# Four transformer layers on eight cores: modulation rows by dense products, new places for early steps, and another rule for unread products

## The chip, the cores and the metric

The kernel runs as one program on the 8 cores of one Trainium2 chip, two dies of four cores each. Every core has five engines with a queue of instructions each: PE (TensorE, matrix products), DVE (VectorE), ACT (ScalarE), POOL (GpSimd) and SP (SyncE, which here only issues DMA transfers). Engines wait for each other on semaphores, and each works its queue in order. The metric is the device time of the slowest core in microseconds; lower is better.

## The reference

Two sequences of 512 tokens, 144 channels wide, go through four transformer layers. Each layer makes six vectors of 144 from a condition vector, two shifts, two scales and two gates, and uses them around an attention (16 heads of 9 channels) and an MLP (four times the width, GELU):

```
ada = silu(c) @ W_ada + b_ada
shift_msa, scale_msa, gate_msa, shift_mlp, scale_mlp, gate_mlp = split(ada, 6)
h = norm(x) * (1 + scale_msa) + shift_msa
x = x + gate_msa * attention(h)
h = norm(x) * (1 + scale_mlp) + shift_mlp
x = x + gate_mlp * mlp(h)
```

Layer 0 is this. Layer 1 uses an RMS norm with a gain, normalizes queries and keys and takes tanh of the gates. Layer 2 has an MLP of four experts, of which each token takes two. Layer 3 normalizes queries and keys again.

## The kernel before

Each core computes one sequence (four tiles of 128 tokens) through layers 0 to 2, and in layer 3 only its own tile of queries. No core talks to another.

The work is cut into steps, named by kind, layer, tile and so on. `var`, `xn`, `xT` are the norm and the transposed, modulated activations; `qkv` and `qkv_tail` the projections; `turn_k`, `spread_*`, `rows_k` and `rows_q` bring keys and queries into the rows that the score products read (`rows_q` and `rows_k` by DMA transfers that SP issues, three for each tile); `max_early`, `max_late` and `max` are score products on PE (line 884) whose maximum DVE takes (line 1250); `max_rows` turns the maxima on PE, ACT copies them, and SP moves them by DMA (`mx_moving`, line 787) under the queries; `exp` is the score product again, now the other way round and with the maximum in it (line 904), whose exponential ACT takes (line 1065); `pv*` the product with the values (line 921); `out_copy`, `turn_*`, `oT`, `proj` finish the attention; `fc1_*`, `inner`, `outer`, `fc2*` and `add` are the MLP. For two tiles of queries in layers 0 to 2 and the one of layer 3 the scores come in two parts, over the first keys (SOON) and the rest (LATE).

`plan()` sets the order. It lays the steps on five engines by a table of durations (`PARTS`), and where several could go next on an engine it takes the one with the longest way to the end, corrected by a number for each kind (`HEAD_START`). `INPUTS_AT` says from when a step's inputs are there. PSUM is used as banks that a step takes and an engine frees: two for the maxima (`MAXB`, freed by DVE), two for `exp` and projections (`KEYB`, freed by ACT), one each named `ACTB`, `DVEB`, `WIDE`.

The modulation is made per layer by four steps. A `mods` step makes two vectors, a shift and a scale, as columns: sixteen products of one column each, with blocks of the weights as the stationary side (lines 846 and 847, `ps<-sT,ada` and `ps<-sT,ada_tail`). A `gate` step makes a gate as a row of 144 columns that is the same on all 128 partitions, with the broadcast condition `sB` as the stationary side (`ps<-ada,sB`). The weights come by DMA (line 727, `ada<-in_ada`) a layer at a time.

**Unread products.** `turn_on` (line 827) issues products of 512 columns whose result nobody reads, to keep PE at work. Their number ahead of a step is the time for which the plan has PE idle before that step, divided by `TURN_US`, at most eight. They stand behind the wait for the step's bank and ahead of the wait for its input:

```
def turned_bank(kinds, bank, read, *step):
    n = use(kinds, *step)
    if n >= 2:
        pe.wait_ge(read, n - 1)
    turn_on(step, bank + n % 2)
```

## Time and profile before

| what | value |
|---|---|
| time, 3 runs | 470.32 us median (466.84 to 471.53) |
| the profiled execution | 468.86 us, of which the slowest core's span 467.1 us |
| spans of the eight cores | 457.5 to 467.1 us |
| mean granted PE clock of the cores | 0.935 to 0.957 |
| PE busy on the slowest core | 406.6 us (87%), 4346 instructions |
| DVE, ACT, POOL busy | 313.6, 257.7, 87.1 us |

The page is of the slowest core, core 5. A granted clock of 1.0 is 2.4 GHz and 0.5 is 1.2 GHz, and rows show no other level; a value in between is a mean over a stretch with both. A core's time at 1.2 GHz in a stretch is therefore twice what the clock lacks to 1, times the stretch. Matmuls overlap in the records, so a group's time runs from the first one's start to the last one's end.

### The profile page before, as it was taken

The page shows a single profiled execution, that of the slowest core. Times are in us where ns is not written, and L with a number is a line of the kernel's source. Part 1 is how long each engine was busy: PE and PEld are TensorE (multiplying, and loading weights), DVE is VectorE, ACT ScalarE, POOL GpSimd, SP SyncE. Part 2 cuts the span into 40 slices and gives each one's busy share as a digit, 9 for nine tenths or more (in the row PEclk, how much of TensorE's full clock was granted, in tenths as well). Part 3 has the DMA queues.
Part 4 walks back from the last instruction along what each step waited for, and adds up shares of the span by engine and source line. Part 5 has one row for each costly group of instructions (what it writes and reads, how often), then busy time and mean ns, then how long its engine had stood idle before and what let it go on. Part 6 is the DMA issues. An engine that isn't in the chain of part 4 may idle for free.

```text
span 467.1 us, 11437 instructions; the slowest of 8 cores (457.5 to 467.1 us)
## 1 busy us (share of the span) xinstructions
PE 406.6 (87%) x4346; PEld 302.3 (65%) x4346; DVE 313.6 (67%) x853; ACT 257.7 (55%) x609; POOL 87.1 (19%) x110
## 2 busy tenths in 40 slices
PE   7887999999978699989997799987899988797865
PEld 4645666777855466657675575767678886684534
DVE  7572788677468667877734778876867566666631
ACT  6542676666734363646775466735577655443631
POOL 2470000000685440000021100000000522202000
PEclk9965799999998897999999999998999999997997
DMA  6131041060021601000011211000000011110000
GB/s 159 39 109 43 2 136 38 2 236 6 8 82 32 184 10 31 3 2 2 2 30 46 64 41 32 2 2 1 2 1 2 2 30 30 30 31 0 2 1 6
DMA packets 11787, 17.29 MB, mean 37 GB/s; under 512 B 2060, under 2 KB 10553, under 8 KB 11586
## 3 DMA queue, kind: packets, MB, share of 16 engines
q1 hardware_dynamic: 11735, 16.58, 12.1%
q8 instruction: 35, 0.57, 0.5%
q14 instruction: 17, 0.14, 0.1%
HBM read 8.64 MB, written 0.07 MB: 19 GB/s over the span
## 4 chain that ended last, share of the span: by engine, by line
PE 57%; DVE 15%; ACT 9%; issue 7%; DMA 4%; POOL 4%; SPq 2%; ACTq 0%; DVEq 0%; POOLq 0%
PE ps L846 9%; PE ps L921 9%; PE ps L847 9%; PE ps L884 9%; PE ps L904 8%; PE ps L984 7%; DVE mx L1250 3%; POOL hrstd L1491 3%; ACT probs L1065 3%; DMA q_rows<-mx_moving 3%; DVE hid L1367 3%; PE ps L827 2%; DMA k_rows<-k_flat 1%; PE ps L842 1%; ACT hT_tail L1089 1%
## 5 line engine op out<-in xcount | busy, mean ns | idle before, releaser
L1250 DVE TENSOR_REDUCE mx<-ps 128x2 f32<-128x512 f32 (+3 forms) x212 | 136.5, 674 | 44.1 <-PE ps L884 43.0
L1065 ACT ACTIVATE probs<-ps 128x512 f32<-128x512 f32 x208 | 114.5, 590 | 42.9 <-PE ps L904 42.0
L884 PE MATMUL ps<-k_rows,q_rows 128*128 128x256 bf16 (+4 forms) x320 | 80.4, 330 | 7.6 <-DVE mx L1250 4.0
L904 PE MATMUL ps<-q_rows,k_rows 128*128 128x128 bf16 x832 | 76.7, 231 | 7.1 <-DMA q_rows<-mx_moving 4.1
L904 PEld LDWEIGHTS ps<-q_rows,k_rows 128*128 128x128 bf16 x832 | 58.2, 104 | 26.9 <-ACT probs L1065 10.5
L1486 POOL TENSOR_TENSOR rstd<-mv,half 128x1 f32<-128x1 f32 x29 | 16.0, 551 | 297.3 <-DVE mv L1314 229.6
L921 PE MATMUL ps<-probs,v_unit 128*32 128x128 f32 x1664 | 63.2, 281 | 0.3
L1367 DVE SCALAR_TENSOR_TENSOR hid<-hid,hid_x 128x640 f32<-128x640 f32 x50 | 41.0, 826 | 26.1 <-ACT hid L1117 21.1
L846 PE MATMUL ps<-hT,main 128*128 128x128 f32 x250 | 50.4, 284 | 2.9 <-ACT hT_tail L1089 2.1
L921 PEld LDWEIGHTS ps<-probs,v_unit 128*32 128x32 f32 x1664 | 41.2, 110 | 12.7 <-issue 5.8
L847 PE MATMUL ps<-hT_tail,tail 128*128 128x128 f32 x250 | 48.9, 278 | 0.0
L884 PEld LDWEIGHTS ps<-k_rows,q_rows 128*128 128x128 bf16 (+1 forms) x320 | 26.8, 103 | 30.0 <-DVE mx L1250 15.7
L984 PE MATMUL ps<-main,hid 128*128 128x144 f32 x250 | 38.8, 301 | 8.4 <-DVE hid L1367 8.2
L1491 POOL TENSOR_TENSOR hrstd<-hvar,half 128x16 f32<-128x16 f32 x13 | 37.7, 2901 | 30.5 <-DVE hvar L1394 29.9
L846 PEld LDWEIGHTS ps<-hT,main 128*128 128x128 f32 x250 | 39.3, 196 | 6.3 <-ACT hT_tail L1089 3.3
L984 PEld LDWEIGHTS ps<-main,hid 128*128 128x128 f32 x250 | 34.1, 198 | 12.6 <-DVE hid L1367 7.7
L847 PEld LDWEIGHTS ps<-hT_tail,tail 128*128 128x128 f32 x250 | 38.7, 196 | 0.0
L827 PE MATMUL ps<-identb 128*128 128x512 bf16 x71 | 23.7, 411 | 12.7 <-DVE mx L1250 6.8
L1116 ACT ACTIVATE hid_x<-ps 128x512 f32<-128x512 f32 x25 | 14.9, 596 | 27.2 <-PE ps L847 27.2
L1087 ACT ACTIVATE hT<-ps,mod 128x128 f32<-128x128 f32 x29 | 13.3, 460 | 25.3 <-PE ps L843 25.3
L1122 ACT ACTIVATE hid<-hid 128x640 f32<-128x640 f32 x25 | 18.4, 734 | 12.5 <-DVE hid L1367 12.3
L846 PE MATMUL ps<-main,hT 128*128 128x144 f32 (+2 forms) x72 | 20.5, 369 | 2.4 <-ACT hT_tail L1089 2.3
(170 smaller groups left out, 539.9 us busy)
## 6 DMA issues: line engine op xcount, KB each, us to landing
q_rows<-q_flat SPq DMA_DIRECT2D x39, 108.0 KB
k_rows<-k_flat SPq DMA_DIRECT2D x30, 108.0 KB
main<-in_main SPq DMA_DIRECT2D x1, 2666.0 KB, 11.3
main<-in_main SPq DMA_DIRECT2D x3, 720.0 KB, 6.9
ada<-in_ada SPq DMA_DIRECT2D x3, 432.0 KB
main<-in_main SPq DMA_DIRECT2D x4, 216.0 KB
q_rows<-mx_moving SPq DMA_DIRECT2D x40, 4.0 KB
ada<-in_ada SPq DMA_DIRECT2D x1, 288.0 KB
```

The source lines that it names most:

```text
L827: pe.matmul(ps[:, bank], identb[:], identb[:].unsqueeze(1).broadcast_to([P, NT, P]), start=True, stop=True)
L846: pe.matmul(o, lhs, rhs, start=True, stop=False)
L847: return pe.matmul(o, lhs_tail, rhs_tail, start=False, stop=True)
L884: last = pe.matmul(bank[:, i * width:(i + 1) * width], q_rows[0:rows, t, first_head + i], k_rows[l % 2][0:rows, kts[0]:kts[-1] + 1, first_ ...
L904: last = pe.matmul(bank[:, i * P:(i + 1) * P], k_rows[l % 2][:, kt, g * G + i], q_rows[:, t, g * G + i], start=True, stop=True)
L921: last = pe.matmul(ps[OC * i:OC * (i + 1), OUTB, g * P:(g + 1) * P], v_unit[l % 2][:, kt, g * G + i, :], probs[:, slot, i, :], start=(kt = ...
L984: last = pe.matmul(ps[:, DVEB, 0:C], hid[:, hidden_buffer(l, t, e), c, :], w["w2"][:, e, c, :], start=(c == 0), stop=(c == FC - 1))
L1065: act.activation(flat(probs[:, n % RING]), ps[:, KEYB + bank % 2], ACT.Exp).then_inc(key_read, 1)
L1122: act.activation(m, m, ACT.Tanh, scale=2 * GELU_SCALE).then_inc(hid_tanh, 1)
L1250: dve.tensor_reduce(mx[:, t, part, first_head:first_head + count], scores, AX.X, ALU.max).then_inc(max_read, 1)
L1367: dve.scalar_tensor_tensor(out=m, in0=m, scalar=1.0, in1=flat(hid_x[:, b]), op0=ALU.add, op1=ALU.mult).then_inc(hid_inner if kind == "inne ...
L1491: signal(pool.tensor_tensor(hrstd[:, heads], hvar[:, heads], half[:].broadcast_to([P, H]), ALU.pow), k_rstd if kind == "head_var" else q_r ...
```

## The change

It has four parts.

1. Except for `mods` and the first gate of layer 0, which come first, the two vectors of a `mods` step and the gate that belongs to them are made by one `ada` step: two products (four instructions) of 432 columns with `sB` as the stationary side, so that all three come out as rows. ACT copies two of them to SBUF and the third as the gate; POOL multiplies the two by an identity matrix (128x256 and 16x32); DVE sums each row of that, which gives the vectors as columns again. Seven `mods` and seven `gate` steps become seven `ada` steps.
2. Places. `INPUTS_AT` holds the modulation of layer 1 back to 60 and of layer 2 to 100; the queries of tiles 2 and 3 of layer 0 go to their rows only after the maxima of tile 1; the planner's numbers for kinds are new. `scale_gains` (four small DVE operations) and the clearing of `v_unit0` move away from the start of DVE's queue, the latter to POOL.
3. Unread products: the divisor is 0.25 where the plan has few columns within 3.4 of the step on either side, and 0.5 elsewhere, in place of 0.45. In the whole program 131 stand in place of 71, of which 27 in place of 14 stand ahead of score products for maxima, 32 in place of 11 ahead of `xT`, and 5 as before ahead of `fc1`.
4. What waits for `mods` and `gate` now waits for `ada`.

```diff
-TURN_US = 0.45
+TURN_US = {True: 0.25, False: 0.5}
 MOST_TURNS = 8
+NEAR_US = 3.4
+FEW_COLUMNS = 3600
...
+    "mods": (("PE", 2.0), ("DVE", 0.6)), "gate": (("PE", 0.55), ("ACT", 0.3)), "ada": (("PE", 1.5), ("ACT", 0.8), ("POOL", 1.5), ("DVE", 0.85)),
...
+             ("var", 0, 3, 0): 8.4, ("ada", 0, 1): 12.0, ("gate", 0, 0): 12.0, ("ada", 1, 0): 60.0, ("ada", 2, 0): 100.0}
 HEAD_START = {
-    "rows_q": -7, "spread_d": 3, "spread_a": -11, "turn_k": 3, "split_q": -15, "heads_q": -30, "mods": -12, "gate": 39,
+    "rows_q": -7, "spread_d": -5, "spread_a": -10, "turn_k": 3, "split_q": -15, "heads_q": -30, "mods": 4, "gate": 23,
...
+COLUMNS = {
+    "max": 512, "max_early": 512, "max_late": 384, "max_rows": 128, "exp": 512, "pv": 2048, "pv_early": 1024,
...
+    for t in range(PARTED[0], NT):
+        also((("rows_q", 0, t), "SP"), last(("max_rows", 0, PARTED[0] - 1, SOON, NH2 - 1)))
...
+    turns = {}
+    for at, step in begun:
+        near = sum(COLUMNS[s[0]] for when, s in begun if abs(when - at) < NEAR_US)
+        turns[step] = min(MOST_TURNS, int(idle[step] / TURN_US[near < 2 * FEW_COLUMNS]))
...
-                for _ in range(min(MOST_TURNS, int(idle[step] / TURN_US))):
+                for _ in range(turns_before[step]):
...
+                if kind == "ada":
+                    pe.wait_ge(silu_ready, 2)
+                    pe.wait_ge(ada_in[l], 48)
+                    cols = slice(ADA[2 * step[2]] * C, (GATES[step[2]] + 1) * C)
+                    take(ACT_BANK, act_read, *step)
+                    two(ps[:, ACTB, 0:3 * C], sB[:, 0], sB[0:ONE + 1, 1], ada[l][:, cols],
+                        ada_tail[l][:, cols]).then_inc(ada_psum, 1)
...
+                    act.activation(mod_rows[:].rearrange("p s c -> p (s c)"), ps[:, ACTB, 0:2 * C],
+                                   ACT.Copy).then_inc(mods_copied, 1)
+                    act.activation(gate[:, l, i], ps[:, ACTB, 2 * C:3 * C],
...
+                    dve.wait_ge(mods_picked, n + 1)
+                    for m, r, picks in ((mod, P, mod_picks[:]), (mod_tail, TAIL, mod_tail_picks[0:TAIL])):
+                        link(dve.tensor_reduce(m[0:r, l, 2 * g:scale + 1], picks, AX.X, ALU.add))
...
-                link(dve.memset(v_unit[0][:], 0.0))
...
+                        last = pool.tensor_tensor(picks, mod_rows[0:r, :, c0:c0 + r],
+                                                  ident[0:r, 0:r].unsqueeze(1).broadcast_to([r, 2, r]), ALU.mult)
```

PE in layer 0, from the second half of the first tile's maxima on, before (L884 is a score product for a maximum, L892 the turning of maxima, L1019 a key spread, L904 an exp product, L846 and L847 on `sT,ada` a `mods` step and on `ada,sB` a gate; the last two rows are the first gate of layer 1):

```order
L884 MATMUL ps<-k_rows,q_rows 128x256 x2
L1019 MATMUL ps<-k_flat,spread 96x512 x2
L846 MATMUL ps<-sT,ada 128x1
L847 MATMUL ps<-sT,ada_tail 128x1
L846 MATMUL ps<-sT,ada 16x1
L847 MATMUL ps<-sT,ada_tail 16x1
...
L892 MATMUL ps<-identb,mx_parts 16x128
L1019 MATMUL ps<-k_flat,spread 96x512
L884 MATMUL ps<-k_rows,q_rows 128x256 x2
L904 MATMUL ps<-q_rows,k_rows 128x128 x8
L846 MATMUL ps<-ada,sB 128x144
L847 MATMUL ps<-ada_tail,sB 128x144
```

The same place now (L925 is the score product, L933 the turning, L1060 the spread, L945 the exp product, L962 the product with the values, L880 and L881 the modulation):

```order
L925 MATMUL ps<-k_rows,q_rows 128x256 x2
L1060 MATMUL ps<-k_flat,spread 96x512
L880 MATMUL ps<-ada,sB 128x432
L881 MATMUL ps<-ada_tail,sB 128x432
L925 MATMUL ps<-k_rows,q_rows 128x256 x4
L1049 MATMUL ps<-identb,parts 108x128 x4
L933 MATMUL ps<-identb,mx_parts 16x128
L925 MATMUL ps<-k_rows,q_rows 128x256 x8
L933 MATMUL ps<-identb,mx_parts 16x128
L945 MATMUL ps<-q_rows,k_rows 128x128 x4
```

The sixteen one-column products and the first gate of layer 1 are gone from between the maxima and the first exps, and the 432 columns of layer 0's second modulation stand ahead of the first turning.

SP in layer 0 before (L772 brings queries to their rows, L787 the maxima under them, L727 to L729 are the modulation weights of layer 1, L732 its projection weights):

```order
L780 DMA k_rows<-k_flat 27x4x512 x3
L772 DMA q_rows<-q_flat 27x4x512 x12
L787 DMA q_rows<-mx_moving 2x8x128 x2
L727 DMA ada<-in_ada 128x864
L728 DMA ada_tail<-in_ada_tail 16x864
L729 DMA ada_tail<-in_ada_tail 1x864
L787 DMA q_rows<-mx_moving 2x8x128 x2
L732 DMA main<-in_main 128x432
```

And now (L805, L820, L760 to L762 and L765 in the same parts):

```order
L805 DMA q_rows<-q_flat 27x4x512 x6
L820 DMA q_rows<-mx_moving 2x8x128 x2
L760 DMA ada<-in_ada 128x864
L761 DMA ada_tail<-in_ada_tail 16x864
L762 DMA ada_tail<-in_ada_tail 1x864
L820 DMA q_rows<-mx_moving 2x8x128 x2
L765 DMA main<-in_main 128x432
L767 DMA tail<-in_tail 16x1152
L768 DMA tail<-in_tail 1x1152
L805 DMA q_rows<-q_flat 27x4x512 x6
L820 DMA q_rows<-mx_moving 2x8x128 x2
```

Six of the twelve query transfers moved behind four transfers of maxima and the loads of layer 1's first weights, and ahead of the first maxima of the LATE part.

PE in layer 1, from the last maxima of tile 0's LATE part on, before: a gate and a `mods` step of layer 3 stand between score products.

```order
L846 MATMUL ps<-ada,sB 128x144
L847 MATMUL ps<-ada_tail,sB 128x144
L884 MATMUL ps<-k_rows,q_rows 128x256 x4
L846 MATMUL ps<-sT,ada 128x1
L847 MATMUL ps<-sT,ada_tail 128x1
L846 MATMUL ps<-sT,ada 16x1
L847 MATMUL ps<-sT,ada_tail 16x1
...
L892 MATMUL ps<-identb,mx_parts 16x128
L884 MATMUL ps<-k_rows,q_rows 128x256 x4
L904 MATMUL ps<-q_rows,k_rows 128x128 x8
```

And now (L861 are unread products):

```order
L925 MATMUL ps<-k_rows,q_rows 128x256 x4
L861 MATMUL ps<-identb 128x512 x2
L925 MATMUL ps<-k_rows,q_rows 128x256 x2
L861 MATMUL ps<-identb 128x512
...
L933 MATMUL ps<-identb,mx_parts 16x128
L861 MATMUL ps<-identb 128x512 x4
L925 MATMUL ps<-k_rows,q_rows 128x256 x2
...
L945 MATMUL ps<-q_rows,k_rows 128x128 x8
```

The modulation has gone to other places, and nine unread products stand ahead of the maxima of tile 1.

## Rows read from the trace of the kernel before

**Rows 1.** Spans and granted clock by core: core, span, mean clock.

```profile
core 5: 467.1 us, clock 0.935
core 6: 457.5 us, clock 0.957
```

**Rows 2.** The page: its first line, and the clock in 40 slices of the span.

```profile
span 467.1 us, 11437 instructions; the slowest of 8 cores (457.5 to 467.1 us)
...
PEclk9965799999998897999999999998999999997997
```

**Rows 3.** Stages of core 5: stretch, its length, busy time of each engine, clock, DMA.

```profile
32.00:36.00 4.00, 4.00 (x14) 2.61 (x14) 1.35 (x2) 1.18 (x3) 3.37 (x12) 0.50 0.27 78
...
40.00:44.00 4.00, 1.26 (x10) 0.92 (x8) 1.29 (x2) 1.09 (x2) 0.00 (x0) 0.50 0.43 126
```

**Rows 4.** The stage 28 to 52 us by core, core 5 ahead of core 6.

```profile
28.00:52.00 24.00, 20.05 (x123) 13.83 (x122) 11.12 (x25) 6.49 (x15) 7.25 (x14) 0.51 0.17 50
...
28.00:52.00 24.00, 19.68 (x173) 13.39 (x173) 13.39 (x30) 8.20 (x19) 6.37 (x14) 0.72 0.17 50
```

**Rows 5.** Timelines: first score product and first attention copy, core 5, then core 6.

```profile
26.55 0.39 PE L884 MATMUL ps<-k_rows,q_rows 128*128 128x256 bf16 x2 [1.35 <-DVE k_rows L1446]
...
54.71 0.60 ACT L1072 ACTIVATE attn_t<-ps 128x512 f32<-128x512 f32 x1 [0.98 <-PE ps L921]
...
25.64 0.39 PE L884 MATMUL ps<-k_rows,q_rows 128*128 128x256 bf16 x2 [1.35 <-DVE k_rows L1446]
...
51.06 0.60 ACT L1072 ACTIVATE attn_t<-ps 128x512 f32<-128x512 f32 x1 [0.86 <-PE ps L921]
```

**Rows 6.** Timeline of core 5, 27 to 45 us: start, duration, instruction [idle before].

```profile
27.82 4.89 SPq L772 DMA_DIRECT2D q_rows<-q_flat  x6
...
40.20 1.06 PE L904 MATMUL ps<-q_rows,k_rows 128*128 128x128 bf16 x8
...
40.41 0.47 SPq L727 DMA_DIRECT2D ada<-in_ada  x1
...
44.56 0.82 PE L846 MATMUL ps<-ada,sB 128*128 128x144 f32 x2 [3.30 <-issue]
```

**Rows 7.** Timeline of PE: a projection, a gate, first and last of a `mods` step.

```profile
16.18 0.65 PE L846 MATMUL ps<-main,hT 128*128 128x288 f32 x2
...
16.67 0.65 PE L847 MATMUL ps<-tail,hT_tail 128*128 128x288 f32 x2
...
177.02 0.48 PE L846 MATMUL ps<-ada,sB 128*128 128x144 f32 x2 [0.18 <-ACT mx_moving L1056]
177.44 0.51 PE L847 MATMUL ps<-ada_tail,sB 17*128 17x144 f32 x2
...
178.32 0.28 PE L846 MATMUL ps<-sT,ada 128*128 128x1 f32 x2
...
179.85 0.20 PE L847 MATMUL ps<-sT,ada_tail 17*16 17x1 f32 x2
```

**Rows 8.** The stage 178 to 190 us of core 5.

```profile
178.00:190.00 12.00, 11.59 (x107) 8.08 (x105) 7.70 (x21) 5.02 (x12) 0.00 (x0) 0.72 0.09 27
```

**Rows 9.** Timeline of PE: unread products (L827) and the step behind them.

```profile
423.06 0.88 PE L827 MATMUL ps<-identb 128*128 128x512 bf16 x3 [2.04 <-DVE mx L1250]
...
423.74 0.85 PE L884 MATMUL ps<-k_rows,q_rows 128*128 128x384 bf16 x2
...
450.68 1.46 PE L827 MATMUL ps<-identb 128*128 128x512 bf16 x6
...
453.42 0.33 PE L842 MATMUL ps<-ident,xn 128*128 128x128 f32 x1 [1.28 <-DVE xn L1328]
```

**Rows 10.** Timeline of PE: a wait in layer 1.

```profile
161.03 0.58 PE L904 MATMUL ps<-q_rows,k_rows 128*128 128x128 bf16 x4 [3.42 <-DMA q_rows<-mx_moving]
```

**Rows 11.** Timeline of POOL: first and last clearing for later layers.

```profile
26.86 3.72 POOL L1469 MEMSET tail<- 128x1216 f32 x2
...
35.92 0.10 POOL L1479 MEMSET earlier<- 128x4 f32 x1
```

More of the change, by code:

```diff
@@ L154 @@
 PARTS = {
-    "mods": (("PE", 2.0), ("DVE", 0.6)), "gate": (("PE", 0.55), ("ACT", 0.3)),
+    "mods": (("PE", 2.0), ("DVE", 0.6)), "gate": (("PE", 0.55), ("ACT", 0.3)), "ada": (("PE", 1.5), ("ACT", 0.8), ("POOL", 1.5), ("DVE", 0.85)),
     "var": (("DVE", 0.75), ("POOL", 0.6)), "xn": (("DVE", 0.35),), "xT": (("PE", 0.27), ("ACT", 0.8)),
@@ L196 @@
 HELD = {
-    "ACTB": (1, {"oT": "ACT", "xT": "ACT", "fc1_last": "ACT", "max_rows": "ACT", "gate": "ACT"}),
+    "ACTB": (1, {"oT": "ACT", "xT": "ACT", "fc1_last": "ACT", "max_rows": "ACT", "gate": "ACT", "ada": "ACT"}),
     "DVEB": (1, {"turn_out": "DVE", "turn_early": "DVE", "turn_late": "DVE",
@@ L205, with mods_made, gate_made @@
 IN_TURN = {"max": "DVE", "max_early": "DVE", "max_late": "DVE", "rows_k": "DVE", "turn_k": "DVE", "spread_d": "DVE",
-           "exp": "ACT", "rows_q": "ACT", "spread_a": "ACT", "qkv": "ACT", "qkv_side": "ACT", "var": "POOL", "head_var": "POOL", "head_rstd_q": "POOL"}
+           "exp": "ACT", "rows_q": "ACT", "spread_a": "ACT", "qkv": "ACT", "qkv_side": "ACT", "var": "POOL", "head_var": "POOL", "head_rstd_q": "POOL", "ada": "POOL"}
+def mods_made(l, i):
+    return ("ada" if l or i else "mods", l, i)
+def gate_made(l, i):
+    return ("ada" if l or i else "gate", l, i), "ACT"
 def weighted(t, part, l):
@@ L251, in norm @@
         put(xT, (xn, "DVE"))
-        also((xT, "ACT"), last(("mods", l, i)))
+        also((xT, "ACT"), last(mods_made(l, i)))
         return last(xT)
@@ L292, in chain_post @@
         put(("oT", l, t), last(turning(l, t, LATE)), following("proj", (("proj", l, t), "PE")))
-        w = put(("proj", l, t), last(("oT", l, t)), last(("gate", l, 0)), following("add", last(("add", l, t))))
+        w = put(("proj", l, t), last(("oT", l, t)), gate_made(l, 0), following("add", last(("add", l, t))))
         w = norm(l, t, 1, w)
@@ L310, in chain_post @@
                 also((("fc2_a", *s), "PE"), (("fc2", l, t, e - 1), "DVE"))
-        return put(("add", l, t), last_fc2, last(("gate", l, 1)))
+        return put(("add", l, t), last_fc2, gate_made(l, 1))
     start = ("turn_k", 0, NT - 1)
-    put(("load", LAST), *[(("fc2", 0, t, 0), "PE") for t in range(NT)], *[(("mods", 0, i), "PE") for i in range(2)],
-        *[(("gate", 0, g), "PE") for g in range(2)])
+    put(("load", LAST), *[(("fc2", 0, t, 0), "PE") for t in range(NT)], (("mods", 0, 0), "PE"), (("gate", 0, 0), "PE"), (("ada", 0, 1), "PE"))
     for l in range(LAYERS):
         ready = ("load", LAST) if l == LAST else start
-        for i in range(2):
-            put(("mods", l, i), following("mods", last(("mods", l, i))), last(ready) if l or i else None)
-        for g in range(2):
-            put(("gate", l, g), following("gates", last(("gate", l, g))), last(ready))
+        if l == 0:
+            put(("mods", 0, 0))
+            put(("gate", 0, 0), last(ready))
+        for i in range(2) if l else [1]:
+            put(("ada", l, i), following("ada", last(("ada", l, i))), last(ready))
     for t in range(NT):
         chain_pre(0, t, None)
+    also((("ada", RMS, 0), "DVE"), (("share", 0, 0), "DVE"))
+    for t in range(PARTED[0], NT):
+        also((("rows_q", 0, t), "SP"), last(("max_rows", 0, PARTED[0] - 1, SOON, NH2 - 1)))
     for l in range(LAYERS):
@@ L443, in plan @@
                 idle[best[0]] = now - free_at[e]
+                begun.append((now, best[0]))
             took = length[best]
@@ L498, in build @@
 def build(nc, a, out):
-    order, idle = plan()
+    order, turns_before = plan()
     place_of = number(order)
@@ L795, in _ @@
                     sp.wait_ge(mlp_psum, max(no("fc2", 0, t, 0) for t in range(NT)) + 1)
-                    sp.wait_ge(mods_psum, max(no("mods", 0, i) for i in range(2)) + 1)
-                    sp.wait_ge(gates_psum, max(no("gate", 0, g) for g in range(2)) + 1)
+                    sp.wait_ge(mods_psum, 1)
+                    sp.wait_ge(gates_psum, 1)
+                    sp.wait_ge(ada_psum, no("ada", 0, 1) + 1)
                     load_ada(l)
@@ L857, in _ @@
                     pe.wait_ge(silu_ready, 1)
-                    pe.wait_ge(ada_first if (l, step[2]) == (0, 0) else ada_in[l], 48)
+                    pe.wait_ge(ada_first, 48)
                     take(DVE_BANK, dve_read, *step)
@@ L1084, in _ @@
                     shift, scale = (SHIFT2, SCALE2) if i else (SHIFT1, SCALE1)
-                    act.wait_ge(mods_ready, no("mods", l, i) + 1)
+                    if l or i:
+                        act.wait_ge(mods_summed, no("ada", l, i) + 1)
+                    else:
+                        act.wait_ge(mods_ready, 1)
                     act.wait_ge(xT_psum, no(*step) + 1)
```

66 lines of the change are left out of this document (48 added, 18 removed).

## The prediction, on record before the changed kernel ran

> **What bounds the kernel now.** I read the list of cores first, then the page's slices, then stages of a few microseconds, then the timeline inside them. The cores run the same program on data of the same shapes, and yet the slowest needs 467.1 us and the fastest 457.5 [rows 1]. The slower has the lower clock. A core at clock c spends 2 x (1 - c) of its span at 1.2 GHz: core 5 60.7 us (0.13 x 467.1), core 6 39.3 us (0.086 x 457.5). So 21.4 us more at half clock go with 9.6 us more of span: 0.45 us for each.
>
> The slices [rows 2] show where: a pit in the third and fourth slice, a smaller one near 180 us, single slices at 0.7 to 0.8 later. The pit, 28 to 52 us, has clock 0.51 on core 5 (2 x 0.49 x 24 = 23.5 us at half) and 0.72 on core 6 (13.4 us) [rows 4]. From the first score product to the first attention copy core 5 needs 28.16 us and core 6 25.42 [rows 5]: 2.74 us for 10.1, or 0.27 each. This is less than 0.45 because DVE's maxima pace the pit beside PE. My price of half clock is therefore 0.27 to 0.45.
>
> Inside the pit a reader is to see two different things. From 32 to 36 us PE is busy for 4.00 of 4 at 0.50; from 40 to 44 it is busy for 1.26, also at 0.50 [rows 3]. In the second stretch PE waits: the first exps begin at 40.20, the weights of layer 1's modulation are issued only at 40.41, behind the query transfers on SP, and the gate that reads them starts at 44.56 after 3.30 us of idling [rows 6]. That gate stands ahead of other work on a queue in order, so all of layer 0 waits for a vector wanted a layer later.
>
> **The change, part by part.** The sum is made against the profiled execution, 468.86 us (span 467.1, 1.8 around it), which lies 0.3% below the median of 470.32.
>
> *The early pit.* (a) Nothing of layer 1's modulation is left there: -3.3 us of wait [rows 6]. (b) PE's work in the pit was three gates of 0.93 us (177.02 to 177.95) and a `mods` step of 1.73 (178.32 to 180.05) [rows 7], 4.5 together. One gate and one `ada` step remain. No row shows 432 columns; the nearest, four instructions with 288, take 1.14 us (16.18 to 17.32) [rows 7]. The lower bound is that; 1.5 times that, 1.7, is the upper; I take 1.5. So 0.93 + 1.5 = 2.4, and -2.1. (c) The clock: at 0.27, the whole 23.5 us would be worth 6.3. More columns stand close together there now, with the sixteen one-column products gone, but core 6, which had no different order, kept 13.4 us at half. I take 2.6, about what core 6 has ahead of core 5. Together **-8.0**. The best end is -3.3 - 2.1 - 6.3 = -11.7. The bad end comes from SP: six query transfers (0.81 us each, 4.89 together [rows 6]) now stand ahead of the first LATE maxima. What was moved ahead of them gains as much as what is behind loses, so I take nothing, but if the exps come to wait for all 4.9 while (a) and (c) fail, the pit is 2.8 longer.
>
> *The pit near 180 us.* 178 to 190 has clock 0.72 [rows 8], 6.7 us at half, worth 1.8 to 3.0. A gate and sixteen one-column products stood just there; nine products of 512 columns stand there instead. I take **-2.4**, bounds 0 and -3.0.
>
> *The other six modulation steps.* They took 6 x (0.93 + 1.73) = 16 us of PE, and take 6 x 1.5 = 9. They could stand in waits, and few things wait for them, so I take a quarter of the 7: **-1.5**, bounds 0 and -7.
>
> *Half clock elsewhere.* 60.7 - 23.5 - 6.7 = 30.5 us remain, at 0.45 worth 13.7. Products were added ahead of `xT` and maxima for this. I take **-2.5**, bounds 0 and -13.7; the kernel before had 71 such products, also ahead of idle places, and has these 30.5 us in spite of them.
>
> *Sixty more unread products.* One takes 0.24 us at full clock (six in 1.46 [rows 9]), so 14.4 us in all. Whether they cost depends on what they stand before. At 450.68 six end at 452.14, and the step behind still waits 1.28 us for DVE: hidden [rows 9]. At 423.06 three follow a wait of 2.04 us for DVE to free the bank, and the score product that was ready stands behind them: paid [rows 9]. This second kind grew from 14 to 27, so 13 x 0.24 = 3.1 on the path where DVE has nothing left in hand; the 21 more ahead of `xT` are of the first kind. **+3.0**, bounds 0 and 14.4, or 28.8 at half clock.
>
> *The `ada` step's other engines.* ACT copies three vectors instead of one, POOL multiplies, DVE sums. Modulation of layers 1 to 3 is made long before it is read, and POOL is busy 87 us in all, so these are covered; without that cover each step would add its chain of hops. The exception is layer 0's second: its POOL products stand behind clearings that run to 36.0 us [rows 11], and DVE's queue, in order, would wait there in the pit, with the maxima behind it. Between 0 and 3 us; I take **+0.5**, since the sum stands some way down DVE's queue. At the start, clearing `v_unit0` leaves DVE (under -0.8) and a few unread products are added (under +0.9): nothing.
>
> Untouched: PE's 3.42 us wait at 161 us for a transfer of maxima [rows 10], behind the load of layer 3 on the same queue.
>
> Sum: -8.0 - 2.4 - 1.5 - 2.5 + 3.0 + 0.5 = -10.9, so **458.0 us**. The likeliest case's own range is 450 (early pit at its best, -3.7, and another 4 of clock elsewhere) to 464 (half the clock gains missing, products at twice their price).
>
> **What else could happen.**
>
> *The clock does not come back.* In rows 3 PE is busy throughout and has the low clock all the same, so closing gaps may not raise it. Then (a), (b) and the quarter remain, -6.9; the 13 paid products cost 4.6, half of them at half clock; +0.5. Result -1.8: 467. For it: core 6 has 13.4 us at half in the same order. Against: its clock did return, with 173 PE records where core 5 had 123 in the same 24 us [rows 4].
>
> *The low clock is only the aftermath of waits.* Then the part of the pit from 44.56 on, 7.4 us, returns at 0.27 to 0.45, and nothing of the busy stretch before: about -2.7 on top of the last case, 464. The Trainium skill ("TensorE: Matmul & The Clock Gate", section "What's actually happening") says that the clock follows how busy the engine has recently been. By that rule a PE kept busy has its full clock, and unread products in busy places buy nothing. The trace disagrees where PE is 4.00 of 4 busy at 0.50 [rows 3].
>
> *All of it returns.* Both pits at their best, -11.7 and -3.0, half of the 13.7 elsewhere, -1.5 for the modulation, products hidden: -23.1, 446. Core 6 is faster by 9.6 with 21.4 us fewer at half, so it takes twice that step.
>
> *Slower: the unread products are paid.* They stand behind the bank wait and ahead of ready work, and a planner's idle time is not the chip's. If half the sixty come on the path at 1.2 GHz, 30 x 0.48 = 14.4: 468.9 - 6.9 + 14.4 + 0.5 = 477. It decides from 11.1 us of paid products on (46 at full clock, 23 at half, with no clock gained), which makes 1% more than before. For it: 423.74 [rows 9], and that most sit near DVE-paced maxima. Against: PE in such places waits up to 2 us for each bank, which a product of 0.24 mostly shortens.
>
> *The change does not do what it says* in one respect: the modulation held back to 60 may meet an equally late load. But it is issued earlier now on SP and wanted later, so I fold this into the second of these cases.
>
> **How the numbers follow.** Forecast 66%; no clock 13%; aftermath only 4%; all returns 8%; slower 9%. A measurement of this kernel tells about 1% from no change. Below 465.6 (1% under the median) lie the first, the third and the fourth: 0.78. Within 1% lies the second: 0.13. Above lies the last: 0.09. The range, 449 to 468, holds the forecast's own range, 464 and 467, and leaves out nearly all of 446 and all of 477, with small tails of the first: some 2 in 10.
>
> **What will show it.** Right on the early pit: no PE wait of 3 us between the first exps and the next maxima; from first score product to first attention copy 19 to 22 us on the slowest core instead of 28.16. Right on clock: stage 28 to 52 well over 0.51, 178 to 190 over 0.72, mean clocks of 0.95 or more on all cores. Right on `ada`: four instructions in about 1.5 us, no wait behind them. Right on products: score products that follow them at once grow by a few microseconds in all, and most groups of L861 are followed by a wait for another engine. Wrong if DVE's idle time ahead of maxima grows by more than 5 us, if the exps wait for maxima of the LATE part behind the six query transfers, or if the time falls while half clock does not, since then my price of it was no price but a mark of something else.

## The result, and the profile after

The changed kernel takes 455.93 us (median of 4 runs, 455.35 to 457.39); the kernel before, on the same chip in turn with it, 469.84 (466.84 to 471.53). The ratio is 0.9715, 95% interval 0.966 to 0.9771. The forecast was 458.0 with 449 to 468. The profiled run took 455.84 against 468.86, 13.0 us less. Here and below, times are medians of all executions, while ratios and intervals leave out executions in which one die ran at a lower clock than usual.

| what | before | after |
|---|---|---|
| span of the slowest core | 467.1 us (core 5) | 454.1 us (core 0; core 5: 454.0) |
| spans of the eight cores | 457.5 to 467.1 | 447.5 to 454.1 |
| mean granted clock of the cores | 0.935 to 0.957 | 0.972 to 0.986 |

Core 5 is the one compared below, since its rows stand ahead of the prediction and it is 0.1 us from the slowest. List of cores after, and the page's clock in 40 slices (of core 0), which answer to [rows 1, 2]:

```profile
core 0: 454.1 us, clock 0.979
...
core 2: 447.5 us, clock 0.985
...
core 5: 454.0 us, clock 0.972
```

```profile
PEclk9998999989999999999999999979999999999998
```

The pit in the third and fourth slice is gone, and so is the one at 180 us; one slice of 7 is left, near 302 us. The same stages as in [rows 4, 8], core 5, after (PE busy, PEld, DVE, ACT, POOL, clock, DMA share, GB/s):

```profile
28.00:52.00 24.00, 20.81 (x249) 13.24 (x252) 20.82 (x40) 14.11 (x29) 8.88 (x17) 0.93 0.21 63
...
178.00:190.00 12.00, 11.91 (x183) 7.66 (x183) 11.26 (x33) 8.04 (x19) 0.00 (x0) 1.00 0.02 4
```

In 28 to 52 the clock is 0.93 where it was 0.51, twice as many instructions went through PE, and DVE is now busy for 20.82 of 24 us where it was for 11.12. On the eight cores the stage's clock is 0.86 to 1.00 after and was 0.50 to 0.72 before. To see where the 13 us went, I cut both spans at the same events: first score product, first attention copy, first exp of layers 1, 2 and 3, end. Before:

```profile
26.55:54.71 28.16, 24.01 (x179) 16.35 (x180) 14.73 (x32) 8.41 (x18) 8.61 (x16) 0.58 0.16 48
54.71:149.30 94.59, 86.24 (x1057) 65.00 (x1056) 70.12 (x198) 60.54 (x140) 25.55 (x21) 0.99 0.20 67
149.30:267.50 118.20, 103.87 (x1187) 74.64 (x1186) 78.12 (x208) 65.59 (x157) 18.62 (x27) 0.93 0.13 36
267.50:429.20 161.70, 143.92 (x1536) 114.88 (x1535) 116.76 (x316) 90.08 (x217) 20.73 (x21) 0.96 0.06 16
429.20:467.10 37.90, 27.84 (x295) 17.73 (x293) 15.52 (x44) 15.88 (x34) 3.22 (x2) 0.91 0.01 3
```

After:

```profile
26.83:44.70 17.87, 15.54 (x161) 9.78 (x160) 16.17 (x31) 9.64 (x22) 9.91 (x19) 0.90 0.14 41
44.70:143.40 98.70, 87.42 (x1000) 60.66 (x997) 70.48 (x198) 60.40 (x143) 29.73 (x29) 0.98 0.22 70
143.40:253.10 109.70, 99.10 (x1175) 68.51 (x1176) 80.16 (x211) 65.41 (x160) 20.85 (x32) 1.00 0.14 41
253.10:415.50 162.40, 144.97 (x1549) 116.05 (x1548) 116.79 (x317) 90.14 (x217) 20.76 (x21) 0.98 0.05 14
415.50:454.00 38.50, 29.62 (x304) 18.51 (x304) 15.41 (x43) 15.66 (x33) 3.13 (x2) 0.93 0.01 4
```

The second number is the length: -10.3 in the early pit, +4.1 from there to layer 1, -8.5 in layer 1 (clock 0.93 to 1.00), +0.7 and +0.6 behind it, and +0.3 ahead of the first score product. Together -13.1. What the +4.1 and the -8.5 are to each other is taken up behind the experiments.

### The profile page after: what moved, and what is told of

It is laid out like the page before. It is cut to its first block, busy times and chain, and to the rows that moved or that the text cites. A ratio compares the mean times of both kernels' runs of the same rounds, so it can differ in the third digit from the quotient of the medians.

```text
span 454.1 us, 11357 instructions; the slowest of 8 cores (447.5 to 454.1 us)
## 1 busy us (share of the span) xinstructions
PE 399.1 (88%) x4294; PEld 288.0 (63%) x4294; DVE 316.5 (70%) x851; ACT 258.2 (57%) x616; POOL 96.6 (21%) x126
## 4 chain that ended last, share of the span: by engine, by line
PE 62%; DVE 16%; ACT 8%; issue 6%; POOL 4%; DMA 3%; SPq 1%; ACTq 0%; DVEq 0%; POOLq 0%
PE ps L880 9%; PE ps L962 9%; PE ps L945 9%; PE ps L881 9%; PE ps L925 8%; PE ps L1025 7%; DVE mx L1310 5%; PE ps L861 4%; DMA q_rows<-mx_moving 3%; ACT probs L1115 3%; POOL hrstd L1563 2%; DVE hid L1427 2%; PE ps L972 2%; PE ps L876 1%; PE ps L1060 1%
## 5 line engine op out<-in xcount | busy, mean ns | idle before, releaser
L945 PE MATMUL ps<-q_rows,k_rows 128*128 128x128 bf16 x832 | 74.7, 222 | 9.2 <-ACT probs L1115 4.0
L925 PE MATMUL ps<-k_rows,q_rows 128*128 128x256 bf16 (+4 forms) x320 | 74.7, 310 | 5.6 <-DVE mx L1310 3.4
L945 PEld LDWEIGHTS ps<-q_rows,k_rows 128*128 128x128 bf16 x832 | 54.1, 99 | 31.2 <-ACT probs L1115 15.0
L962 PE MATMUL ps<-probs,v_unit 128*32 128x128 f32 x1664 | 61.7, 277 | 0.2
L880 PE MATMUL ps<-hT,main 128*128 128x128 f32 x250 | 52.1, 292 | 1.7 <-ACT hT_tail L1142 1.0
L861 PE MATMUL ps<-identb 128*128 128x512 bf16 x131 | 37.9, 394 | 16.0 <-DVE mx L1310 8.1
L881 PE MATMUL ps<-hT_tail,tail 128*128 128x128 f32 x250 | 50.4, 285 | 0.0
L962 PEld LDWEIGHTS ps<-probs,v_unit 128*32 128x32 f32 x1664 | 40.6, 109 | 12.8 <-issue 5.4
L880 PEld LDWEIGHTS ps<-hT,main 128*128 128x128 f32 x250 | 40.8, 203 | 5.0 <-ACT hT_tail L1142 1.5
L925 PEld LDWEIGHTS ps<-k_rows,q_rows 128*128 128x128 bf16 (+1 forms) x320 | 26.4, 99 | 26.8 <-DVE mx L1310 14.8
L881 PEld LDWEIGHTS ps<-hT_tail,tail 128*128 128x128 f32 x250 | 40.1, 202 | 0.0
L861 PEld LDWEIGHTS ps<-identb 128*128 128x128 bf16 x131 | 11.7, 100 | 30.5 <-DVE mx L1310 11.1
```

The costliest lines, as they stand in the source:

```text
L861: pe.matmul(ps[:, bank], identb[:], identb[:].unsqueeze(1).broadcast_to([P, NT, P]), start=True, stop=True)
L880: pe.matmul(o, lhs, rhs, start=True, stop=False)
L881: return pe.matmul(o, lhs_tail, rhs_tail, start=False, stop=True)
L925: last = pe.matmul(bank[:, i * width:(i + 1) * width], q_rows[0:rows, t, first_head + i], k_rows[l % 2][0:rows, kts[0]:kts[-1] + 1, first_ ...
L945: last = pe.matmul(bank[:, i * P:(i + 1) * P], k_rows[l % 2][:, kt, g * G + i], q_rows[:, t, g * G + i], start=True, stop=True)
L962: last = pe.matmul(ps[OC * i:OC * (i + 1), OUTB, g * P:(g + 1) * P], v_unit[l % 2][:, kt, g * G + i, :], probs[:, slot, i, :], start=(kt = ...
```

## The experiments

Each time stands beside runs of the kernel before on the same chip. The chip is not the same for all experiments, so kernels are compared by their ratios to the kernel before. The changed kernel's is 0.9715 (0.966 to 0.9771).

**1. The former rule for unread products.**

```diff
-        turns[step] = min(MOST_TURNS, int(idle[step] / TURN_US[near < 2 * FEW_COLUMNS]))
+        turns[step] = min(MOST_TURNS, int(idle[step] / 0.45))
```

> The changed kernel with the former rule for unread products (idle time of the plan divided by 0.45 everywhere: 81 products in place of 131). Theory A, the new rule buys clock: half clock on the slowest core rises from 21 to 28 us to some 40 or more, at 0.42 us each +5 to +7, less some 5 us of products that are no longer paid: 457 to 460. Theory B, the gain is in the order and the places, and the products are only paid: 50 x 0.24 = 12 us fewer of them, half of them on the path, so about 450, with half clock as it was.

455.6 us, ratio 0.9726 (0.9693 to 0.9759): no difference. The clocks are a little lower (0.964 to 0.987), so the 50 products more of the new rule seem to give back in clock about what they cost. Neither theory had this.

**2. No unread products.**

```diff
-        turns[step] = min(MOST_TURNS, int(idle[step] / TURN_US[near < 2 * FEW_COLUMNS]))
+        turns[step] = min(MOST_TURNS, 0 * near)
```

> The changed kernel without any of the 131 unread products (the nine at the start stay). The trace of the changed kernel has 17.6 us of products that are followed at once by their step. Theory A: those 17.6 us go, but half clock rises by 50 us or more at 0.42: 455.9 - 17.6 + 21 or more, so 460 to 470. Theory B: the clock hardly changes, and the time falls to 440 to 446.

466.71 us, ratio 0.9954 (0.9924 to 0.9983): theory A. Its list of cores:

```profile
core 0: 464.3 us, clock 0.923
...
core 2: 456.4 us, clock 0.938
```

Core 0 spends 71.5 us (2 x 0.077 x 464.3) at half clock where the changed kernel's slowest spends 19.1 (2 x 0.021 x 454.1; its core 5, 25.4). All products together are worth some 11 us, and the 81 that the former rule sets bring it all.

**3. One-column modulation in the new places.** The kernel before with `INPUTS_AT`, `HEAD_START`, rule and the other moves of the change; `mods` and `gate` remain.

```diff
-    "rows_q": -7, "spread_d": 3, ..., "mods": -12, "gate": 39,
...
+    "rows_q": -7, "spread_d": -5, ..., "mods": -6, "gate": 23,
...
+             ..., ("mods", 1, 0): 60.0, ("gate", 1, 0): 60.0, ("mods", 2, 0): 100.0, ("gate", 2, 0): 100.0}
```

> The changed kernel with the modulation as before, in one-column products and gates of their own, with the new places, numbers for kinds and rule. Theory A, density counts: six steps of 1.73 + 0.93 us in place of 1.81 each are 5 us more on PE, and the pit of 28 to 52 us keeps a clock near 0.6 to 0.75: 462 to 468. Theory C, the places and the removed wait did it: the pit's clock is above 0.85 all the same, and of the 5 us a part is paid: 456 to 460.

471.96 us, ratio 1.007 (1.0043 to 1.0096), slower than either theory had it. The stage 28 to 52 on its slowest core, and its longest wait on PE:

```profile
28.00:52.00 24.00, 22.08 (x282) 14.20 (x280) 20.60 (x50) 13.96 (x31) 7.94 (x15) 1.00 0.23 65
```

```profile
159.57 1.01 PE L921 MATMUL ps<-q_rows,k_rows 128*128 128x128 bf16 x8 [4.19 <-DMA q_rows<-mx_moving]
```

The pit is mended without one dense step: theory C there (28 to 52 at 0.86 to 1.00 on the eight cores). The time is lost later, most of it in layer 1, which takes 120.6 us on core 4 where the changed kernel's core 5 takes 109.7. PE waits 4.19 us there for a transfer of maxima. Two `mods` and two `gate` steps run from 168.3 to 175.5 us, and the clock is at half behind them on core 4 (175 to 185), around them on others; from 165 to 200 us it is 0.80 to 0.95. The numbers for kinds of the change go with its dense steps, and I chose that for `mods` myself, so this run says what the pit needs, but not what density is worth.

**4. Six DVE instructions moved.**

```diff
-                    if l + 1 == LAST:
-                        dve.wait_ge(qkv_in[LAST], 48)
-                        centre_heads(LAST)
...
                 if kind == "split_k":
+                    if step == ("split_k", LAST - 1, 1):
+                        dve.wait_ge(qkv_in[LAST], 48)
+                        centre_heads(LAST)
```

> The changed kernel, with the six DVE instructions that centre layer 3's weights (2.3 us) moved from ahead of the first inner step of layer 2's MLP, where PE waits 3.19 us for DVE at 302.6 and then runs 6.8 us at half clock, to a step at 229 where DVE sits idle for 3.45 us. If that wait is theirs: 2.3 us of wait and up to 6.8 x 0.42 = 2.9 of clock go: 451 to 453.5. Rival: the wait is that of the routing's chain on DVE, and the moved instructions delay the step at 229: 456 to 458.

452.88 us, ratio 0.966 (0.9628 to 0.9691), 2.6 us less by the ratios, though the intervals overlap (0.966 to 0.9691). The products with the second MLP weights of layer 2's first expert, in the changed kernel (core 5) and in this one (core 1):

```profile
302.64 2.77 PE L1025 MATMUL ps<-main,hid 128*128 128x144 f32 x10 [3.19 <-DVE hid L1427]
```

```profile
301.44 1.49 PE L1025 MATMUL ps<-main,hid 128*128 128x144 f32 x10 [0.96 <-DVE hid L1424]
```

The wait falls from 3.19 to 0.96 us on each of the eight cores. So 2.23 us of it were the centring's. The ten products behind it take 1.49 us on all cores now; in the changed kernel they take 2.77 on cores 0 and 5 and 1.49 to 2.22 on the others.

**5. The hold alone**, in the kernel before:

```diff
-             ..., ("gate", 0, 1): 12.0}
+             ..., ("gate", 0, 1): 12.0, ("mods", 1, 0): 60.0, ("gate", 1, 0): 60.0, ("mods", 2, 0): 100.0, ("gate", 2, 0): 100.0}
```

> The kernel before, with one difference: the modulation of layer 1 held back to 60 and of layer 2 to 100, still in one-column products and gates. Theory P, the wait for layer 1's weights made the early pit: the 3.3 us go, the pit's clock rises, and 4 to 8 us are kept at the end: 461 to 466. Theory D, the pit's clock needs dense modulation or the other order too: the wait goes, the pit stays at a clock near 0.6, and what was moved out is paid later: 467 to 470.

460.1 us, ratio 0.9801 (0.9764 to 0.9837): theory P, and a little better than it had. Core 5 in three parts of 28 to 52, columns as above:

```profile
28.00:32.00 4.00, 2.44 (x19) 1.25 (x17) 3.89 (x8) 0.86 (x2) 3.83 (x3) 1.00 0.32 90
32.00:42.00 10.00, 10.00 (x54) 7.53 (x53) 5.25 (x14) 3.60 (x8) 3.42 (x12) 0.52 0.21 50
42.00:52.00 10.00, 9.58 (x145) 6.22 (x142) 7.97 (x17) 7.10 (x14) 0.00 (x0) 0.97 0.09 34
```

The last part is at 0.97 now (0.84 to 1.00 on the eight cores; before, 0.51 to 0.55 on six of them and 0.74 and 0.78 on cores 4 and 6); ten microseconds ahead of it, in which PE is busy throughout, stay at 0.52 (0.50 to 0.66). Four numbers in a table bring some 9 of the 13 us. They do not bring them in the pit alone. Core 5, cut at the same events as above:

```profile
26.58:47.79 21.21, 19.41 (x174) 13.31 (x175) 14.92 (x31) 8.21 (x17) 8.61 (x16) 0.76 0.22 63
47.79:147.51 99.72, 90.88 (x1068) 68.58 (x1069) 70.08 (x201) 60.49 (x142) 27.09 (x25) 0.95 0.20 63
147.51:260.27 112.76, 98.20 (x1190) 72.27 (x1187) 75.92 (x204) 64.69 (x156) 16.64 (x23) 0.98 0.14 40
260.27:420.94 160.67, 143.15 (x1529) 114.07 (x1530) 117.64 (x318) 90.31 (x217) 20.71 (x21) 0.96 0.05 14
420.94:457.39 36.45, 26.13 (x295) 16.35 (x293) 15.60 (x44) 15.87 (x34) 3.22 (x2) 0.97 0.01 3
```

Against the kernel before that is -7.0 in the pit, +5.1 in the rest of layer 0, -5.4 in layer 1, -1.0 and -1.4 behind it. The hold moves layer 2's modulation too, and no run separates what that does from the wait.

**6. Dense modulation alone**: the changed kernel with the former numbers (and -12 for `ada`), rule and places.

```diff
-        turns[step] = min(MOST_TURNS, int(idle[step] / TURN_US[near < 2 * FEW_COLUMNS]))
+        turns[step] = min(MOST_TURNS, int(idle[step] / 0.45))
...
-             ..., ("ada", 1, 0): 60.0, ("ada", 2, 0): 100.0}
+             ...}
...
```

> The kernel before with the dense modulation alone (seven steps of 432 columns in place of sixteen one-column products and a gate each), the former numbers for kinds, rule and places otherwise. By PE's work alone 6 to 7 steps x (2.66 - 1.81) = 5 to 6 us go, a part on the path. Theory D: the clock of the pits at 28 to 52 and 180 us rises as well: 458 to 463. Theory P: the wait for layer 1's weights stays, since a dense step of layer 1 stands in the same place, and the pit with it: 465 to 470.

463.14 us, ratio 0.9877 (0.9834 to 0.992), at the edge of theory D. But P's reason for its number did not hold: the layer-1 step does not stand in the gate's place, since the gate had the number 39 and `ada` has -12. On core 0:

```profile
46.59 0.89 PE L878 MATMUL ps<-ada,sB 128*128 128x432 f32 x2
```

No wait stands ahead of it. So this edit, too, takes the wait out, and it is not shown how much of the 5.8 us is density.

One effect does go with density. From 165 to 200 us this run is at 1.00 on all eight cores, where the kernel before is at 0.85 to 0.90 with PE as busy (core 0 of each, before first):

```profile
165.00:200.00 35.00, 34.12 (x398) 23.09 (x397) 25.42 (x67) 17.57 (x40) 2.29 (x5) 0.90 0.04 12
```

```profile
165.00:200.00 35.00, 34.14 (x420) 21.58 (x417) 30.79 (x81) 21.68 (x52) 4.33 (x9) 1.00 0.04 12
```

The changed kernel and the eighth run, with dense steps too, are at 1.00 there on every core, the seventh on six; the kernels with one-column modulation are below it on every core (third run 0.80 to 0.95, fifth 0.94 to 0.99, ninth 0.85 to 0.90). In the new order dense steps alone do not hold it: with the former rule or without the products ahead of maxima (first and tenth run) it is 0.90 to 0.95 on most cores.

**7. The change without the hold.**

```diff
-             ..., ("ada", 1, 0): 60.0, ("ada", 2, 0): 100.0}
+             ...}
```

> The changed kernel without the two numbers that hold the modulation of layers 1 and 2 back. Theory P: the step of layer 1 comes to stand in the pit again, PE waits some 3 us for its weights, and the clock falls behind it: 461 to 466. Theory D: with dense steps and the new order the wait costs little more than itself: 456 to 459.

455.66 us, ratio 0.9727 (0.9697 to 0.9756): no difference, theory D's number, for the reason of the sixth run: with the new numbers layer 1's step stands at 45.90 us (core 1) with no wait ahead of it. Against that wait the hold and the new numbers do the same thing. Core 1, the slowest, from the first attention copy to layer 1, and layer 1:

```profile
44.72:139.06 94.34, 84.77 (x1001) 59.52 (x999) 72.05 (x202) 60.19 (x143) 29.50 (x29) 1.00 0.23 74
139.06:252.94 113.88, 101.96 (x1179) 70.35 (x1177) 77.79 (x207) 65.69 (x159) 20.59 (x31) 0.97 0.14 39
```

**8. The former numbers for kinds**, with all else of the change (`ada` as in it; the plan's duration of `rows_q` on SP is the former one too):

```diff
-    "rows_q": -7, "spread_d": -5, "spread_a": -10, ..., "ada": -6, ...
+    "rows_q": -7, "spread_d": 3, "spread_a": -11, ..., "ada": -6,
```

> The changed kernel with the planner's former numbers for kinds (dense modulation, holds, the place of the queries of tiles 2 and 3 and the new rule stay). If the new numbers only rearrange work that is hidden, 454 to 458. If they carry a part of the gain (the wait of 3.42 us at 161, which the changed kernel has as 0.86, and its clock): 459 to 463.

461.85 us, ratio 0.9845 (0.9802 to 0.9889): the numbers carry 0.013, or 6 us. With the former numbers, dense steps, hold and rule together are no better than the hold alone. This run's slowest core, core 5, takes 3.7 us more in the early pit than the changed kernel and 4.9 more in layer 1. The pit's clock differs by core, with one order for all; 32 to 42 on core 3 and on core 5:

```profile
32.00:42.00 10.00, 9.97 (x116) 5.74 (x118) 8.16 (x20) 6.64 (x15) 4.01 (x13) 1.00 0.17 53
```

```profile
32.00:42.00 10.00, 9.96 (x35) 5.29 (x36) 4.71 (x9) 3.60 (x9) 5.05 (x14) 0.50 0.00 0
```

Cores 0, 2, 3 and 6 are at 1.00 there, cores 1, 4, 5 and 7 at 0.50, and PE is busy for 9.96 us or more on every one. Just ahead, PE waits 1.73 us for DVE on core 3 and 1.72 on core 5.

**9. The new rule alone**, in the kernel before:

```diff
-TURN_US = 0.45
+TURN_US = {True: 0.25, False: 0.5}
...
+        turns[step] = min(MOST_TURNS, int(idle[step] / TURN_US[near < 2 * FEW_COLUMNS]))
```

> The kernel before with the new rule for unread products alone (123 in place of 71). By the term of the prediction, products at once followed by their step cost 0.24 us each and the clock gives something back: 14 more ahead of score products and some ahead of the first MLP step, +3 to +6, less 2 to 4 of clock: 467 to 472. If the early pit, where hardly any product stands, makes the time, nothing changes: 467 to 470. If products buy clock everywhere: 460 to 465.

470.24 us, ratio 1.0033 (1.0001 to 1.0064): as the prediction's term had it, if anything slower. With the first run: the rule gives nothing in either order.

**10. None ahead of score products for maxima** (27 fewer).

```diff
+    s_max = lambda s: s[0] in ("max", "max_early", "max_late")
...
-        turns[step] = min(MOST_TURNS, int(idle[step] / TURN_US[near < 2 * FEW_COLUMNS]))
+        turns[step] = min(MOST_TURNS, int(idle[step] / TURN_US[near < 2 * FEW_COLUMNS]) * (not s_max(step)))
```

> The changed kernel without the 27 unread products ahead of score products for maxima. If they are paid (they stand behind the bank wait, and all 27 are followed at once by their step in the trace), 5.5 us of products go: 451 to 454. If they hold the clock: half clock rises by 15 us or more, and the time is the same or longer: 456 to 460.

458.02 us, ratio 0.9761 (0.9716 to 0.9807). Against 0.9715 this is not told apart from no change, but the gain of 2 to 5 us that being paid would bring is not there; clocks are lower, 0.956 to 0.974.

**11. None ahead of `xT`** (32 fewer).

```diff
-        turns[step] = min(MOST_TURNS, int(idle[step] / TURN_US[near < 2 * FEW_COLUMNS]))
+        turns[step] = min(MOST_TURNS, int(idle[step] / TURN_US[near < 2 * FEW_COLUMNS]) * (step[0] != "xT"))
```

> The changed kernel without the 32 unread products ahead of the transposes of the normed activations. In the trace half of them (3.6 of 6.8 us) are followed at once by their step. If those are paid and the clock is not theirs: 452 to 454. If they hold the clock at the layers' boundaries and at the end: half clock rises by 10 to 25 us, +4 to +10, less 3.6: 456 to 462.

459.98 us, ratio 0.9805 (0.9758 to 0.9852), clocks 0.967 to 0.975: slower than the changed kernel by 4 us by the ratios, with intervals that only just overlap. That fits products that hold the clock.

**12. Centring moved and a load moved.** To the fourth run:

```diff
-                           (1, LATE): [(load_qkv, 2)], (2, LATE): [(load_rest, 2)]}
+                           (1, LATE): [(load_qkv, 2)]}
...
+                if step == ("max_rows", 0, 2, LATE, 0):
+                    sp.wait_ge(tails_cleared, LAYERS - 1)
+                    load_rest(2)
```

> The run with the centring moved, and the load of layer 2's expert weights (2,666 KB) issued one transfer of maxima earlier, at 70 in place of 85 us, where no other transfer is due for 15 us. In the trace of the former run PE waits 2.50 us at 97 for a transfer of maxima that is issued at 92.0 beside that load, and three cores of eight have 3.4 us at half clock there. If the load is the cause: that wait goes, the first attention of tile 3 starts 2 us earlier, and with the clock 449 to 451.5 against 452.9. Rival: DVE or ACT is late next there, or the load now delays the transfer at 85: 452 to 454.

451.41 us (median of 6), ratio 0.9609 (0.9563 to 0.9654), clear of the changed kernel's. Against the fourth run's 0.966 (0.9628 to 0.9691) it is not clear, so what the load's move adds in time is not shown; that it removes the wait is. The exp that waited, in the fourth run (core 1; four cores have this wait, 1.39 to 2.50 us):

```profile
97.28 0.38 PE L945 MATMUL ps<-q_rows,k_rows 128*128 128x128 bf16 x4 [2.50 <-DMA q_rows<-mx_moving]
```

In this one (core 4) SP issues the load at 70.72, and from 60 to 110 us the only wait of PE of over 0.8 us, on this core as on the others, is one of this kind, 1.01 (1.01 or 1.02 on the others):

```profile
70.72 0.40 SPq L771 DMA_DIRECT2D main<-in_main  x1
```

```profile
76.08 0.46 PE L883 MATMUL ps<-hT,main 128*128 128x128 f32 x2 [1.01 <-ACT hT_tail L1145]
```

It is the fastest of all, some 18 us below the kernel before.

## Why the prediction was right, and where it was not

**The early pit: right in kind, too small.** -8.0 was forecast, -10.3 came (17.87 us between the two events; 19 to 22 was named as the sign; 16.4 to 19.1 on the eight cores). The wait of 3.3 went, as forecast. The clock was mis-sized: I let 2.6 of 6.3 return, and 28 to 52 went from 23.5 to 3.4 us at half clock. Worked out with the price of 0.27, that is 5.4 us. The wait, this and the modulation's work (4.5 to 2.7, below) make 10.5.

My reason for 0.27 was wrong, though the price fits: I had the pit paced by DVE's maxima, while the row of before says that DVE was busy for 11.12 of 24 us [rows 4]. PE at 1.2 GHz paced it, and DVE's maxima waited 11.0 us for PE; now they wait 0.7 (core 5 between the two events, before and after):

```profile
L1250 DVE TENSOR_REDUCE mx<-ps 128x2 f32<-128x512 f32 x16 | 10.7, 685 | 11.2 <-PE ps L884 11.0
```

```profile
L1310 DVE TENSOR_REDUCE mx<-ps 128x2 f32<-128x512 f32 x16 | 10.4, 683 | 0.9 <-PE ps L925 0.7
```

DVE paces the pit now: up to the first attention copy PE's waits are for DVE, the longest this one (core 5, after):

```profile
35.76 0.26 PE L933 MATMUL ps<-identb,mx_parts 128*16 128x128 bf16 x1 [1.38 <-DVE mx_parts L1320]
```

**The cause in the pit.** I gave denser columns as the reason why the clock would return. The runs show two other things. The wait for layer 1's weights held the second half down: without it 42 to 52 is at 0.97 (fifth run). The sixth run, without the wait, has 1.00 there on every core. The first half, 32 to 42, is busy throughout in the fifth run and stays at 0.50 to 0.66 on all eight cores. With dense steps and the former numbers it is 0.50 to 1.00 by core (sixth and eighth run, some cores fully at 1.00), and with the new numbers 0.66 to 1.00, with dense steps or one-column ones (the changed kernel and the third run; no unread product of the changed kernel stands in the pit). So either part helps, and neither decides alone: in the eighth run one order, with PE equally busy and, on cores 3 and 5, the same wait ahead, has both clocks. What decides it on a core is not shown. The rival at 4%, that the low clock is the aftermath of waits, describes what the fifth run did to the pit: the second half returned and the first did not. Its price counted the pit alone, while the fifth run gained most of its time behind layer 0.

**A dense step** was put at 1.5 us, bounds 1.14 to 1.7. Its first and last group, core 5, after:

```profile
29.07 0.89 PE L880 MATMUL ps<-ada,sB 128*128 128x432 f32 x2
29.89 0.99 PE L881 MATMUL ps<-ada_tail,sB 17*128 17x432 f32 x2
```

That is 1.81 us, outside the bounds: columns cost more than in proportion to the 288 columns' 1.14 (1.71 for 432). A step saves 0.85, not 1.16, over a gate and a `mods` step. The pit's modulation is a gate of 0.85 (27.41 to 28.26) and a step of 1.81, together 2.7.

**The pit near 180 us**: clock 0.72 to 1.00, so by the prediction's price the best end of the term (-3.0 for -2.4). Here denser columns were the right reason: in the former order the dense steps alone bring 1.00 on every core, and one-column steps in the new places leave 0.80 to 0.95 (sixth and third run).

**"Untouched" was wrong.** The wait of 3.42 us at 161 [rows 10] is 0.86 in the changed kernel, for the same transfer behind the same load:

```profile
154.17 0.61 PE L945 MATMUL ps<-q_rows,k_rows 128*128 128x128 bf16 x8 [0.86 <-DMA q_rows<-mx_moving]
```

Core 5 shows this at its largest. On the eight cores the wait is 0.97 to 3.42 before and 0.38 to 3.09 after (seven of eight at 1.48 or less), and 2.01 to 4.81 in the eighth run, which has the former numbers. The new numbers put other work ahead of the exp, a projection among it. They need the dense steps for this: the third run, with the new numbers and one-column steps, waits 1.90 to 4.19. Counted from the load's issue (154.42 before, 148.98 after), PE runs out of work 1.1 us later and the exp begins 1.4 us earlier, since the load itself lands sooner:

```profile
main<-in_main SPq DMA_DIRECT2D x1, 720.0 KB, 6.9
```

```profile
main<-in_main SPq DMA_DIRECT2D x1, 720.0 KB, 5.7
```

Why it lands sooner is not shown. I had followed the change's diff on SP, where nothing of this moved, and not the order on PE.

**+4.1 us before layer 1** was no term of mine. PE is busy for 1.2 us more there and idle for 2.9 more, and twenty unread products stand in it in place of 8. They are not the cause: without any product the stretch is longer still (98.7 to 102.9 us by core, second run). The hold is: without it, and with the time the same, the stretch is 94.3 to 94.6 us on all eight cores and layer 1 112.0 to 115.4 (seventh run), where the changed kernel has 95.8 to 99.3 and 109.2 to 112.9. So most of the +4.1 is time that the hold moves out of layer 1, and layer 1's -8.5 is to be read with it: -4.4 in both stretches. The wait at 161 (2.6 less) and the time at half clock (1.9 + 16.5 us before, 3.9 after, by the clocks of the tables, so 3.9 to 6.5 at my price) would make more than that, so something was paid back that no run separates. I had named the 2.4 and shares of other terms.

**Half clock elsewhere and sixty products**: -2.5 and +3.0 were forecast, 0.5 together, and the rule is worth about nothing (first and ninth run). The step's mistake was to price products by what follows them at once, with clock as a separate term: taking such products away gains nothing (tenth, eleventh), and the clocks fall without them. My sign, that most groups of products would be followed by a wait for another engine, did not come: on core 5, 37 of the 48 groups (90 of the 131 products) are followed by their step at once, and 11 by a wait of more than 0.15 us. The sign of being wrong, more idle time of DVE ahead of maxima, did not come either (43.0 us before, 28.6 after). The slower rival, half of the sixty paid, falls with the first run; but in the kernel before it has the sign right (1.0033).

**The small terms.** DVE's sums of layer 0's dense step wait for nobody: POOL's products end at 37.76, and the sums stand at 39.50 in DVE's queue, so no wait where +0.5 was taken; they take 0.85 us of the engine that paces the pit now. The six query transfers made no exp wait.

**The price of half clock.** I took 0.27 to 0.45 from two cores of one execution. The record has more: in the 42 executions of the kernel before on which the experiments' ratios rest, 336 core spans, a straight line through the span against the time at half clock rises by 0.37 us for each. By that line the changed kernel's cores, with 15.9 us at half clock in the mean against 49.0, would take 450.9 us, and they take 450.6. So by this estimate the clock carries about the whole gain. It rests on the spread between cores, not on an experiment, and the parts of the change leave the line on either side: the third run's cores lie 7.0 us above it, the ninth's 4.5 above, the second's 8.7 below.

**How much was luck.** The direction, the early wait and the price of half clock were right. That 458.0 came within 2.1 us of 455.93 was in part luck: the pit's clock returned for another reason than mine, a dense step cost more, the load's wait was put at nothing, and the early pit's 2.3 us beyond its term and layer 1's gain were partly paid back behind them (+0.7, +0.6).

**The rule that I weighed.** The Trainium skill ("TensorE: Matmul & The Clock Gate", section "What's actually happening") has the clock follow how busy the engine has recently been. The second run agrees: where PE's waits are left unfilled, the clock of all cores falls to 0.923 to 0.941. The stretch of PE busy for 4.00 of 4 us at 0.50 [rows 3] is not explained by it, and neither is the fifth run's, 10.00 of 10 at 0.52, nor the eighth's, where a PE busy for 9.96 us or more of 10 is at 0.50 on four cores and at 1.00 on four.

## What to carry to other kernels

Read a stretch of half clock together with the waits beside it, and look for what causes the wait before you fill it: a later due time for work that is wanted late gave 9 us, moving six instructions 2.6, and setting the filler products more densely nothing, though the products that were there are worth 11. Compare the clock on all cores: one order can have both. Before you forecast what a planner's new numbers do, compare the order on each engine at every long wait of the trace, also where the diff says nothing. Where filler work holds a clock, its price and its return belong in one term. When a cut between two stages shows a loss on one side and a gain on the other, ask a run whether it is one shift.

## What the runs showed that was not expected

DVE's conversion of eight maxima takes 0.17 us in the median of 40, but two of them take eight times as long, while POOL clears a buffer, and both end within 0.05 us of that clearing's end (core 5, after; POOL's clearings ahead of each):

```profile
28.76 2.55 POOL L1529 MEMSET tail<- 128x2948 f32 x1
29.94 1.40 DVE L1319 CAST mx_parts<-mx 128x8 bf16<-128x8 f32 x1
...
33.58 1.81 POOL L1534 MEMSET v_unit<- 128x2048 f32 x1
33.97 1.45 DVE L1319 CAST mx_parts<-mx 128x8 bf16<-128x8 f32 x1
```

28.76 + 2.55 is 31.31 and 29.94 + 1.40 is 31.34; 33.58 + 1.81 is 35.39 and 33.97 + 1.45 is 35.42. The other seven cores have the same two, sixteen casts of 1.00 to 1.45 us in all: they begin at different points of the clearing, and each ends within 0.05 us of its end. The kernel before has one on core 5, of 0.64 us, from 29.97 to 30.61, with the clearing ending at 30.58. The second one on core 5 is what PE's wait of 1.38 us at 35.76 hangs on. DVE's reductions of PSUM beside the first of these clearings show no such thing (four in 2.65 us from 27.26). That the clearing holds the cast up is read from these ends; no run moved the clearing, and what it costs in time is not shown.
